# Second layer of a two-layer graph network: each quad of gathers also waits for a step of TensorE

## The chip, the cores and the metric

The kernel runs on one core of one Trainium2 chip. The metric is the device time of one execution in microseconds; the median of the runs counts. Five engines share the work: TensorE (matmuls, with its weight loads shown apart), VectorE, ScalarE, GpSimd and SyncE. GpSimd and SyncE, and ScalarE in some stages, also issue DMAs.

## The reference

Two graph layers, each with a residual and a layer norm, over 6250 nodes of 160 features (64 scalars and 32 vectors of three) and 200,000 edges sorted by `dst`. The change concerns the second layer, cut here to what matters:

```python
h = silu(edge_scalars @ (Wfc1 / 4)); w = h @ (Wfc2 / 8)          # 192 weights of each edge
f0 = x0 @ Wl1_0 ...; f1 = einsum('num,uv->nvm', x1, Wl1_1) ...   # per node: the table f
e0 = f0[edge_src]; e1 = f1[edge_src]                             # gathered per edge
mid0 = w0 * e0 * sh0; mid1 = w3 * einsum('eum,em->eu', e1, sh1) / sqrt(3)
mid2 = w1[:, :, None] * e0[:, :, None] * sh1[:, None, :]; mid3 = w2[:, :, None] * e1 * sh0[:, :, None]
n0, n1, n2, n3 = (segment mean of mid0..mid3 over edge_dst)
x = layernorm(x + sc + alpha * conv)                             # alpha, conv from n0..n3 and weights
```

## The kernel before

The first layer turns edges into messages, which GpSimd scatters to memory with indirect DMAs (L1026), and sums them. A node stage then makes the table `f` (one row of 160 numbers, 640 bytes, per node). The second layer starts near 3406 us and is what the change touches.

In the second layer edges go in order of `dst`. A quad is four tiles of 128 edges; two quads are a batch; four batches are one pass of the loop (`Fori`), which every engine has with its own instructions. There are 392 quads. Engines meet by counting semaphores alone:

- **GpSimd** (`gather`, L2303): for quad `n`, four indirect DMAs fetch the rows of `f` at `edge_src`, 128 rows each, into one of eight buffers `fg` (`RING = 2 * AHEAD = 8`). Ahead of them it waits until the product that last used this buffer is done (`reached(pool, s_msg, n - RING + 1)`) and, every second quad, until ScalarE has converted the indices (L2452). It has no other work in this layer.
- **TensorE** (`step`, called in order `j = 0, 1, 2, ...`, one step per quad): first `node_sums` of quad `j-3` (L2540, 32 small matmuls with 32 weight loads that sum products into nodes, and L2543), then `edge_weights` of quad `j` (L2527, into `ps_w`), and every second step the `hidden_layer` of the batch ahead (L2518); in some steps also transposes or products that finish a tile of nodes (L2553 to L2563). The last matmul of a step adds one to `s_step`. `edge_weights` of step `j` waits until product `j-2` is done (`s_msg`), as it reuses that half of `ps_w`; `node_sums` waits for product `j-3` and for earlier sums (`s_add`).
- **VectorE**: for each `j` it waits for the step (`stepped(dve, j)`), adds the node sums of quad `j-3` into place (`add`, L2358 to L2365), and then multiplies weights by gathered rows (`message`, L2350 and L2352, which waits for the landing `s_fg` of quad `j`); its last instruction adds one to `s_msg`. It also makes one-hot masks (L2326 to L2333) and finishes a tile of nodes every eighth quad.
- **ScalarE**: the activation of the hidden layer (L2444), index conversion, copies. **SyncE**: loads of edge attributes (L2234, L2239), stores.

`s_step` starts with one for the first hidden layer, so step `j` is done when it reaches `j + 2`; `stepped` says so:

```python
def stepped(engine, j):
    engine.wait_ge(s_step, j + 2)
```

Of the kernel before, what the change touches and what calls it, by code (L numbers as in the profile page):

```python
# [568 lines left out]
def gnn_kernel(nc, A, out, scratch):  # L569
# [14 lines left out]
    with outer:  # L584
# [39 lines left out]
        with nc.cleanup_on_exit(), ExitStack() as ctx:  # L624
# [15 lines left out]
            with ExitStack() as pro:  # L640
# [48 lines left out]
                with nc.Block() as block:  # L689
                    @block.sync  # L690
                    def _(sp):
                        flat_dst, flat_src = (A[n].rearrange("p t -> (p t)") for n in ("dst", "src"))
                        sp.wait_ge(s_blank, 2)
                        for tile, flat, s in ((src_t, flat_src, s_src_t), (dst_t, flat_dst, s_dst_t)):
                            sp.dma_start(tile[:, 0:FULL, :], flat[0:FULL * P * P].rearrange("(b p e) -> p b e", p=P, e=P)).then_inc(s, 16)
                            sp.dma_start(tile[0:REST, FULL, :], flat[FULL * P * P:].rearrange("(p e) -> p e", e=P)).then_inc(s, 16)
                        sp.dma_start(before[:, :], A["before"]).then_inc(s_made, 16)
                        sp.dma_start(pos_f[:, TILES - PAD_TILES:], A["pad_place"]).then_inc(s_made, 16)
                        sp.dma_start(group_no[:, :], A["group_no"]).then_inc(s_made, 16)
                        sp.dma_start(dst[:, :], A["dst"]).then_inc(s_dst, 16)  # L700
                        sp.dma_start(next_dst[:, :], A["next_dst"]).then_inc(s_next, 16)
                        sp.dma_start(first_i[:, :], flat_dst.rearrange("(o t e) -> o t e", o=1, e=P)[:, :, 0], allow_slow_non_contiguous=True).then_inc(s_first, 16)
# [1453 lines left out]
        with ExitStack() as ctx:  # L2156
# [58 lines left out]
            def place_of(v):  # L2215
                return v % 2 * 2 + v // 2

            def stepped(engine, j):
                engine.wait_ge(s_step, j + 2)

            def reached(engine, semaphore, value):
                if not isinstance(value, int) or value > 0:
                    engine.wait_ge(semaphore, value)

            with nc.Block() as block:
# [68 lines left out]
                @block.gpsimd  # L2294
                def _(pool):
                    def gather(t, i):
                        n = t * RING + i
                        reached(pool, s_msg, n - RING + 1)
                        if i % 2 == 0:
                            pool.wait_ge(s_index, t * AHEAD + i // 2 + 1)  # L2300
                        pool.sem_inc(s_begun, 1)
                        for v in range(QUAD):
                            nc.gpsimd.indirect_dma_start(out=fg[:, i, place_of(v), :], out_offset=None, in_=f_tab,  # L2303
                                                         in_offset=bass.IndirectOffsetOnAxis(ap=index[:, i // 2, i % 2 * QUAD + v:i % 2 * QUAD + v + 1], axis=0)).then_inc(s_fg[i], 16)

                    for i in range(RING):
                        gather(0, i)
                    with pool.Fori(1, ROUNDS) as t:
                        for i in range(RING):
                            gather(t, i)  # L2310
# [943 lines left out]
```

## Time and profile before

| what | us |
|---|---|
| median of 3 runs | 6467.52 (6462.7 to 6477.04) |
| the profiled execution | 6483.64 |
| its span, first to last instruction | 6481.9 |
| TensorE matmul busy, whole span | 4636.9 (72%) |
| VectorE busy | 4055.9 (63%) |
| GpSimd busy | 3123.5 (48%) |
| the gathers L2303, 1568 of them | 1557.7 busy, 1452.0 idle before them |

PE is TensorE's matmuls, PEld its weight loads, DVE VectorE, ACT ScalarE, POOL GpSimd, SP SyncE. A name with `q_` belongs to the second layer. "Idle before" a group is time in which its engine did nothing ahead of these instructions, put down to what ended it; "issue" means that the profile shows nothing that the engine waited for. Gathers move data outside the engines, and a landing is told by a semaphore.

### The profile page before, as it was taken

Reading aid. Unit: us, or ns where it says so; the run is one execution under the profiler, and the core shown is the slowest. Engines: PE = TensorE matmul, PEld = TensorE weight load, DVE = VectorE, ACT = ScalarE, POOL = GpSimd, SP = SyncE. Lnnn points to the kernel's source line nnn. Section 1 sums busy time; section 2 is a strip of 40 time slices with the busy share of each in tenths; the row PEclk is TensorE's granted clock in tenths of the full one; section 3 lists DMA queues with packets and bytes.
Section 4 is the critical chain, followed back from the end, with each engine's and each line's share of the span. In section 5 each row is a group of like instructions: output and inputs, shape, how many; then the busy total and the mean of one; then the engine's idle time right before and its main releaser. Section 6 shows DMA issues by size and latency. Waiting matters only on the chain. (4 is left out here: it accounts for less than half of the span.)

```text
span 6481.9 us, 111403 instructions
## 1 busy us (share of the span) xinstructions
PE 4636.9 (72%) x32521; PEld 3373.3 (52%) x32521; DVE 4055.9 (63%) x7309; ACT 1153.2 (18%) x3217; POOL 3123.5 (48%) x3249
## 2 busy tenths in 40 slices
PE   3777776777776777699795766666676666676765
PEld 2455555555554555599673444444444444444444
DVE  7877777877777765588563454455455545554554
ACT  0222222222222222100020111111111111111111
POOL 0566656655655656400025555555555554555552
PEclk7778778777777877799896777777777777777777
DMA  3333333333333333499532222222222221222221
GB/s 135 91 94 94 100 93 94 97 97 94 94 100 94 94 99 96 141 302 302 175 98 57 50 50 52 50 51 52 50 50 52 51 51 48 51 53 50 51 50 31
DMA packets 602396, 572.30 MB, mean 88 GB/s; under 512 B 183060, under 2 KB 491412, under 8 KB 602308
## 3 DMA queue, kind: packets, MB, share of 16 engines
q0 software_dynamic: 150528, 258.71, 14.5%
q1 hardware_dynamic: 414772, 227.28, 13.9%
q10 hardware_dynamic: 37008, 85.28, 4.0%
q8 instruction: 38, 0.62, 0.0%
q14 instruction: 50, 0.41, 0.0%
HBM read 412.44 MB, written 158.52 MB: 88 GB/s over the span
## 5 line engine op out<-in xcount | busy, mean ns | idle before, releaser
L2303 POOL DMA_INDIRECT q_fg<-f,q_index x1568 | 1557.7, 993 | 1452.0 <-DVE q_prod L2352 1005.7
L1026 POOL DMA_INDIRECT messages<-stage,place x1568 | 1510.4, 963 | 1027.1 <-ACT stage L1237 543.4
L2540 PE MATMUL q_ps_m<-q_prod,q_onehot_sh 128*32 128x160 f32 x12544 | 970.6, 377 | 611.3 <-issue 346.9
L1328 PEld LDWEIGHTS ps_m<-by_attr,turned 128*128 128x128 f32 x6272 | 1096.3, 226 | 278.8 <-issue 245.8
L1328 PE MATMUL ps_m<-by_attr,turned 128*128 128x160 f32 x6272 | 1203.2, 353 | 13.0 <-issue 7.2
L2365 DVE SCALAR_TENSOR_TENSOR q_sums<-q_ps_m,split_q,q_sums 128x161 f32 x784 | 301.6, 385 | 1435.7 <-issue 1389.4
L2540 PEld LDWEIGHTS q_ps_m<-q_prod,q_onehot_sh 128*32 128x32 f32 x12544 | 513.0, 132 | 993.4 <-issue 667.2
L2527 PE MATMUL q_ps_w<-q_wfc,q_hidden 64*128 64x192 f32 x3136 | 639.6, 453 | 310.2 <-issue 288.8
L1298 PE MATMUL ps_y<-w_xy,xt 32*128 32x256 f32 (+3 forms) x1176 | 480.8, 711 | 509.2 <-ACT xz L1209 266.1
L1237 ACT COPY stage<-ps_m 128x320 f32<-128x320 f32 x784 | 336.5, 435 | 1788.7 <-PE ps_m L1328 942.9
L2527 PEld LDWEIGHTS q_ps_w<-q_wfc,q_hidden 64*128 64x128 f32 x3136 | 401.6, 249 | 462.3 <-issue 440.1
L1118 DVE STREAM_TRANSPOSE by_attr<-by_node 128x2048 f32<-128x2048 f32 (+1 forms) x294 | 547.9, 1915 | 2.7 <-ACT by_node L1212 2.7
L2444 ACT ACTIVATE q_hidden<-q_ps_h 128x512 f32<-128x512 f32 x196 | 117.1, 597 | 2335.8 <-PE q_ps_f L2554 968.1
L1298 PEld LDWEIGHTS ps_y<-w_xy,xt 32*128 32x128 f32 (+1 forms) x1176 | 151.5, 239 | 670.2 <-ACT xz L1209 280.1
L1491 PE MATMUL ps_g<-rows_in,local 128*128 128x161 f32 x3328 | 458.9, 300 | 11.8 <-DVE local L1449 11.8
L1491 PEld LDWEIGHTS ps_g<-rows_in,local 128*128 128x128 f32 x3328 | 458.7, 190 | 13.0 <-DVE local L1449 13.0
L1109 DVE SCALAR_TENSOR_TENSOR masked<-ps_at,quarter,nat 128x2048 f32<-128x2048 f32 x196 | 460.8, 2351 | 7.0
L1112 DVE STREAM_TRANSPOSE turned<-masked 128x2048 f32<-128x2048 f32 x196 | 453.1, 2312 | 6.8
L2352 DVE TENSOR_TENSOR q_prod<-q_ps_w,q_fg 128x384 f32<-128x384 f32 x784 | 396.7, 548 | 0.0
L1212 ACT ACTIVATE by_node<-ps_y 128x256 f32<-128x256 f32 (+1 forms) x980 | 388.3, 483 | 17.7 <-PE ps_y L1298 17.7
L2518 PE MATMUL q_ps_h<-q_scal_t,q_wfc 128*128 128x128 f32 x1568 | 314.4, 359 | 33.3 <-issue 33.2
L1298 PE MATMUL ps_y<-w_z,xz 32*128 32x512 f32 (+1 forms) x392 | 223.8, 657 | 150.4 <-ACT by_node L1212 132.6
(245 smaller groups left out, 4252.9 us busy)
## 6 DMA issues: line engine op xcount, KB each, us to landing
nat<-in_edge_attr SPq DMA_DIRECT2D x392, 256.0 KB
rows_in<-messages ACTq DMA_DIRECT2D x208, 324.0 KB, 3.5
rows_in<-messages SPq DMA_DIRECT2D x208, 324.0 KB, 3.4
messages<-stage,place POOLq DMA_INDIRECT x1568
q_fg<-f,q_index POOLq DMA_INDIRECT x1568
messages<-zeros ACTq DMA_DIRECT2D x49, 324.0 KB, 2.2
q_a<-in_edge_attr SPq DMA_DIRECT2D x196, 64.0 KB
xw<-in_x SPq DMA_DIRECT2D x98, 80.0 KB
```

The source lines that it names most:

```text
L1026: nc.gpsimd.indirect_dma_start(out=msgs, out_offset=bass.IndirectOffsetOnAxis(ap=place[:, r, k:k + 1], axis=0), in_=stage[:, r, k, :], in_ ...
L1109: nc.vector.scalar_tensor_tensor(masked[:, :, :], at, quarter[:, half:half + 1], nat[:, :, :].rearrange("p t (j w) -> p (t j) w", w=32), A ...
L1112: nc.vector.transpose(turned[:, r, half, :], masked[:, :, :].rearrange("p t w -> p (t w)")).then_inc(s_turn, 1)
L1118: nc.vector.transpose(by_attr[:, r, :, c, :].rearrange("p k c h -> p c k h"), by_node[:, r, c, :]).then_inc(s_attr, 1)
L1212: nc.scalar.activation(by_node[:, r, c, b], bank[:, at:at + size].rearrange("p (b c) -> p c b", b=8), ACT.Copy, scale=factor).then_inc(s_e ...
L1298: return nc.tensor.matmul(bank[:, at:at + cols.stop - cols.start], source[rows, :], weights[rows, cols], start=True, stop=True, tile_posit ...
L1328: last = nc.tensor.matmul(ps_m[g % BANKS][:, k % 2 * D0:k % 2 * D0 + D0], turned[:, r, half, k * P:(k + 1) * P], by_attr[:, r, k, :, half] ...
L1491: last = nc.tensor.matmul(ps_g[u % BANKSZ][:, 0:W1_], local[:, u % RINGZ, j, :], rows_in[:, u % RINGZ, j, 0:W1_], start=(j == 0), stop=(j ...
L2303: nc.gpsimd.indirect_dma_start(out=fg[:, i, place_of(v), :], out_offset=None, in_=f_tab, in_offset=bass.IndirectOffsetOnAxis(ap=index[:, i ...
L2352: last = nc.vector.tensor_tensor(prod[:, h % 2, at, part, NS:D0].rearrange("p v (i u) -> p v i u", u=NV), w[:, :, c:c + NV].unsqueeze(2).b ...
L2527: last = nc.tensor.matmul(ps_w[:, g, half, b, 0:192], hidden[rows, par, 2 * g + b, :], wfc2[rows, :], start=True, stop=True, tile_position ...
L2540: nc.tensor.matmul(ps_m[strip, g, 0:D0], oh_sh[:, strip], prod[:, h % 2, g * QUAD + place_of(v), 1 if c < 3 else 0, :], start=(v == 0), st ...
```

## The change

For every quad from the fourth on (`n >= 3`), GpSimd waits for one more semaphore ahead of its four gathers: that TensorE has signalled step `n - 3`. The other two waits stay. Inside the loop `n` is a register expression, so the wait is there for every quad; of the eight quads ahead of the loop, the last five have it.

```diff
                         reached(pool, s_msg, n - RING + 1)
                         if i % 2 == 0:
                             pool.wait_ge(s_index, t * AHEAD + i // 2 + 1)
+                        if not isinstance(n, int) or n >= 3:
+                            stepped(pool, n - 3)
                         pool.sem_inc(s_begun, 1)
                         for v in range(QUAD):
                             nc.gpsimd.indirect_dma_start(out=fg[:, i, place_of(v), :], out_offset=None, in_=f_tab,
```

## Rows read from the trace of the kernel before

**Rows 1.** The page: busy time, share of the span and instructions of each engine.
```profile
PE 4636.9 (72%) x32521; PEld 3373.3 (52%) x32521; DVE 4055.9 (63%) x7309; ACT 1153.2 (18%) x3217; POOL 3123.5 (48%) x3249
```

**Rows 2.** Two stretches by engine: the second layer's steady part, the first layer.
```profile
core 0: us, PE busy (x) PEld busy (x) DVE busy (x) ACT busy (x) POOL busy (x), PEclk, DMA share, GB/s
...
3700.00:6390.00 2690.00, 1851.02 (x16795) 1241.74 (x16796) 1346.57 (x3232) 323.27 (x744) 1397.80 (x1404) 0.73 0.21 51
...
1000.00:2500.00 1500.00, 1098.70 (x4917) 792.58 (x4917) 1143.96 (x1267) 425.69 (x1288) 900.47 (x937) 0.79 0.36 95
```

**Rows 3.** Waits, 3700 to 6390: engine, line, for whom: us, times, longest.
```profile
DVE q_sums L2365 <- issue: 1245.6, 452, 12.6
POOL q_fg L2303 <- DVE q_prod L2352: 912.6, 201, 8.2
...
PE q_ps_m L2540 <- issue: 307.8, 492, 3.3
...
PE q_ps_w L2527 <- issue: 271.9, 403, 2.3
...
PE q_ps_m L2540 <- DVE q_sums L2365: 231.2, 67, 6.2
```

**Rows 4.** Timeline of GpSimd: start, duration, instruction, idle time before it and its end.
```profile
5019.68 0.95 POOL L2303 DMA_INDIRECT q_fg<-f,q_index  x1 [2.55 <-DVE q_prod L2352]
...
5033.46 0.95 POOL L2303 DMA_INDIRECT q_fg<-f,q_index  x1 [0.30 <-issue]
5042.50 0.95 POOL L2303 DMA_INDIRECT q_fg<-f,q_index  x1 [8.09 <-DVE q_prod L2352]
...
5051.66 0.94 POOL L2303 DMA_INDIRECT q_fg<-f,q_index  x1 [4.37 <-DVE q_prod L2352]
...
5074.23 0.95 POOL L2303 DMA_INDIRECT q_fg<-f,q_index  x1 [7.73 <-DVE q_prod L2352]
...
5096.57 0.95 POOL L2303 DMA_INDIRECT q_fg<-f,q_index  x1 [0.31 <-issue]
```

**Rows 5.** Short stretches by engine, columns as in rows 2.
```profile
5021.00:5024.10 3.10, 3.08 (x47) 2.73 (x46) 3.07 (x7) 0.88 (x3) 2.49 (x3) 1.00 0.29 76
5024.10:5028.00 3.90, 1.31 (x3) 0.56 (x3) 3.18 (x8) 0.00 (x0) 2.98 (x4) 0.82 0.32 69
...
5032.00:5036.00 4.00, 0.95 (x2) 0.73 (x3) 0.00 (x0) 0.00 (x0) 1.90 (x2) 0.50 0.24 61
...
5037.20:5041.20 4.00, 4.00 (x46) 2.98 (x46) 1.87 (x6) 0.00 (x0) 0.00 (x0) 0.62 0.00 0
...
5044.00:5049.00 5.00, 0.00 (x0) 0.00 (x0) 2.33 (x9) 0.00 (x0) 2.69 (x3) 0.81 0.37 82
5049.00:5053.30 4.30, 4.07 (x42) 2.85 (x43) 3.85 (x11) 3.69 (x5) 1.33 (x2) 0.50 0.00 1
5053.30:5057.00 3.70, 3.70 (x46) 2.87 (x46) 2.56 (x5) 1.00 (x4) 2.79 (x4) 0.92 0.28 68
...
5086.10:5098.50 12.40, 7.25 (x37) 2.16 (x35) 3.16 (x8) 0.00 (x0) 8.98 (x9) 0.72 0.28 68
```

**Rows 6.** Waits of TensorE in the first layer, 1000 to 2500 us.
```profile
PE ps_y L1298 <- issue: 10.9, 7, 7.1
```

**Rows 7.** Timeline of TensorE and VectorE; columns as in rows 4.
```profile
5037.24 2.36 PE L2540 MATMUL q_ps_m<-q_prod,q_onehot_sh 128*32 128x160 f32 x32
...
5040.68 1.01 DVE L2352 TENSOR_TENSOR q_prod<-q_ps_w,q_fg 128x384 f32<-128x384 f32 x2
...
5041.81 1.29 PE L2540 MATMUL q_ps_m<-q_prod,q_onehot_sh 128*32 128x160 f32 x32
...
5043.03 0.92 PE L2527 MATMUL q_ps_w<-q_wfc,q_hidden 64*128 64x192 f32 x8
...
5098.52 0.76 PE L2540 MATMUL q_ps_m<-q_prod,q_onehot_sh 128*32 128x160 f32 x3 [0.98 <-issue]
```

**Rows 8.** Timeline at the two ends of the second layer.
```profile
3431.28 1.65 PE L2527 MATMUL q_ps_w<-q_wfc,q_hidden 64*128 64x192 f32 x8 [2.03 <-issue]
...
6433.25 1.01 DVE L2352 TENSOR_TENSOR q_prod<-q_ps_w,q_fg 128x384 f32<-128x384 f32 x2
```

## The prediction

> **What bounds the kernel now.** I read the busy times of the page first [rows 1]: no engine is full (TensorE 72%, VectorE 63%, GpSimd 48%), so shares decide nothing and the second layer has to be read by itself. Its steady stretch, 3700 to 6390 us [rows 2], holds 1404 gathers, which is 351 quads, so a quad (one step of TensorE) takes 2690 / 351 = 7.66 us. What a step costs each engine: GpSimd four gathers of 0.95 us with 0.30 between them [rows 4], 5.0 us; VectorE 1346.6 / 351 = 3.8 us busy; TensorE 1851 / 351 = 5.3 us busy, in (16795 + 16796) / 351 = 96 matmuls and weight loads [rows 2]. Nobody needs 7.66.
>
> The waits of the stretch [rows 3] say where the rest goes. GpSimd waits 912.6 us for the products of VectorE: its ring of eight buffers is full, so gathers are not late. VectorE idles 1245.6 us ahead of its sums on "issue"; the releaser isn't seen, but in the code the wait for TensorE's step stands there. TensorE idles 307.8 + 271.9 us inside groups of matmuls for nothing the profile shows, and only 231.2 us for VectorE. So the late one is TensorE, mostly by stalls without a partner.
>
> The gathers in order of time [rows 4] and TensorE's counts in short stretches [rows 5] show when it stalls. Sixteen gathers make a round of some 31 us (5042.50 to 5074.23): four, a rest, twelve without a rest, and 8 us of rest. In the run of twelve that began at 5019.68, TensorE issues 47 + 46 instructions in the 3.1 us from 5021, and then 3 + 3 and 2 + 3 in stretches of 4 us. It is back at full pace at 5037.24 [rows 7] (46 + 46 in 4 us [rows 5]), soon after the last gather ended (5034.41) and the traffic went to zero. A second run repeats it: 46 + 46 in the 3.7 us from 5053.3. A third crawls faster, 37 + 35 in 12.4 us. I read it as a reserve of about 92 instructions that TensorE can run while gathers flow and that fills only when they rest. That is an inference; no row names the resource. Against it stands the first layer, where GpSimd's scatters are under way and traffic flows at 95 GB/s, and TensorE's largest idle on "issue" is 10.9 us in 1500 [rows 2, 6]; but it issues only 4917 + 4917 instructions there, 6.6 per us against 12.5 here.
>
> **The change, part by part.** Nothing is removed. GpSimd gets one more wait per quad from the fourth on, 389 in all. The wait instruction itself I cost at nothing, as its bookkeeping can run ahead while the engine spends 5.0 us on a quad. Between gathers GpSimd rests 0.30 us where it waits for nothing [rows 4]; if the cover is gone, one such gap more a quad is the upper bound, 389 x 0.30 = 117 us. Behind the wait stand this quad's four gathers and all later ones (GpSimd has no other work in this layer); VectorE's product waits for those, and through it TensorE.
>
> What the wait does is shorten GpSimd's lead. Before, quad n starts when product n-8 is done. After, it starts when step n-3 is done, which is always later: that step's own matmuls waited for product n-5. When TensorE stalls in step j, GpSimd has quads up to j+2 to go on with, and no longer up to j+7. It comes to rest sooner, and the end of step j starts it again at once. Before, VectorE's product had to come first, some 4.4 us behind the step (full pace returned at 5037.24 as the step ended, product over at 5040.68 + 1.01 = 5041.69 [rows 7]).
>
> I work out one turn of the new pattern from the end of step j, which releases quad j+3.
> (a) Wake-up: product over at 5041.69, gather at 5042.50: 0.8 us, taken for the new wait too.
> (b) TensorE ends step j+1 within about the 5.0 us of that quad: 2.1 us for a short step at full clock (5041.81 to 5043.95 [rows 7]), 5.3 in the mean, stalls in it. That releases quad j+4: eight gathers in a row, 10.0 us.
> (c) From the last gather's end to TensorE at pace: 5034.41 to 5037.24 is 2.8 us, 5097.52 to 5098.52 is 1.0 [rows 4, 7]. I take 2.0.
> (d) What is left of step j+2 then. Two steps are 192 instructions. The traffic comes 0.8 us (a) and 1.4 us after the step (1 GB/s up to 5053.3 with a gather issued at 5051.66 [rows 4, 5]); in these 2.2 us TensorE runs about 60, as 32 matmuls with 32 loads take 2.36 us after a stall, at half clock (0.50 in it, 0.62 in the 4 us behind it [rows 5, 7]). The reserve is 92. The crawl then lasts 10.0 - 1.4 + 2.0 - 3.6 = 7 us at 1.25 to 5.8 instructions per us [rows 5], 9 to 41; I take 20. Left: 192 - 60 - 92 - 20 = 20. Sixteen take 0.92 us at full clock [rows 7], so some 1.9 at half: 2.0 us.
> The turn is 0.8 + 10.0 + 2.0 + 2.0 = 14.8 us for two steps, **7.4 us a step**.
>
> TensorE's waits for VectorE go in this pattern: product j is over 4.4 us after step j, and TensorE asks for it in step j+2. Landing stays hidden: a quad released at the end of step j is needed after step j+3, more than a turn later, against 5.0 us of issue and 1.4 us to the bytes.
>
> Sum: from step 0 at 3431.28 to the last product at 6433.25 + 1.01 [rows 8] is 3003 us. After: three steps at either end without gathers beside them at the mean 5 us, 30 us, and 386 at 7.4, 2856: 2886 us, **117 us less**. The profiled execution took 6483.6 us (span 6481.9 and 1.7 around it), 16 us more than the median of the runs, 6467.5. So 6483.6 - 117 - 16 = 6351, say **6350 us**. Break-even is a pace of 2973 / 386 = 7.70.
>
> Ends: with nothing left over the turn is 12.8, 6.4 a step: 2500 us, -503. With the crawl at its slowest (31 left, 3.1 us) and (c) at 2.8 the turn is 16.7, 8.35 a step: 3253, +250. For the clock I take no gain: each restart comes at half clock, as now.
>
> **A rule against it.** The argument rests on stalls that end as the gathers' traffic ends [rows 4, 5, 7]. The Trainium skill, "SBUF — State Buffer", section "SBUF: two separate sides", says that DMA traffic and the engines reach this memory by disjoint ports and cannot slow each other there. By that rule the gathers' data would not be what holds TensorE, and the time would stay near 6467. The trace neither names the place nor rules this out.
>
> **The rivals.**
> (1) *The gathers are innocent: the change does not do what it seems to.* The stalls come by themselves about every 31 us and the gathers only pile up beside them. GpSimd needs 4 x 5.0 = 20 us of the 30.6 us of four steps, so the lost lead is not missed: 7.66 a step, 6467 us, as long as steps between stalls stay above 5.0 us. For it: the unnamed resource and the quiet first layer. Against it: two runs of twelve of two end 1.0 to 2.8 us before TensorE's return.
> (2) *One quad per turn: slower.* If the reserve fills only in part in the 4 us of quiet of a turn, step j+1 does not end before GpSimd has run dry, and every step pays a turn alone: 0.8 + 5.0 + 2.0 + about 1 = 8.8 us; 30 + 386 x 8.8 = 3427, +424, 6890 us. For it: rests of up to 8.09 us now, and none so long after. Against it: after 2.55 us of rest (5019.68) 93 instructions ran at once. It decides where two steps take over 15.4 us; between that and 16.7 lies the milder slower case, two quads with the slowest crawl.
> (3) *The stalls go.* Short runs never empty the reserve: in the run of four at 5042.50 no "issue" stall is to be seen. Then GpSimd sets the pace, 5.0 + 0.8 = 5.8 us, up to the 6.4 of the lower end: 2269 to 2500 us, 5735 to 5965 us. Against it: 92 + 60 is less than two steps, and TensorE issued nothing at all from 5044 to 5049, beside that run [rows 5]: its waits for VectorE (longest 6.2 us [rows 3]) fell there.
>
> **How the numbers follow.** Forecast, two quads a turn at 7.0 to 7.65 a step (6200 to 6450 us): 0.40. Under 7.0, rival 3 with it: 0.19. Rival 1, or a balance within 0.2% (13 us, about what a measurement of this kernel can tell from no change): 0.10. Two quads a turn with a slow crawl, 7.75 to 8.35: 0.20. Rival 2: 0.11. So faster 0.59, same 0.10, slower 0.31. The range leaves out about 1 in 10 at each side: 6090 (6.73 a step) to 6640 (8.15). The forecast's own is 6200 to 6450.
>
> **What would show it.** Right: GpSimd's wait ahead of gathers is for TensorE's step and no longer for VectorE's product; gathers come in runs of 8, not 4 and 12; rests are 4 to 5 us, not 2.5 to 8; TensorE's crawls last up to 7 us, not 12; its 231 us for VectorE nearly go. Wrong: crawls of 10 us or more every 31 us (rival 1); runs of four, a crawl in each (rival 2); no crawl at all (rival 3); or VectorE waiting for a gather's landing.

## The result and the profile after

The changed kernel takes 6135.5 us (median of 8 runs, 6119.58 to 6145.76) against 6465.11 (8 runs, 6450.15 to 6487.85) for the kernel before on the same chip: a ratio of 0.9486, 95% interval 0.9467 to 0.9504. That is 330 us less. The direction was forecast and the range held the time, but the forecast was 117 us less: the gain is nearly three times as large. The forecast's own range, 6200 to 6450, does not hold the time; it fell into the case of under 7.0 us a step, which stood at 0.19.

The profiled execution took 6159.86 us (span 6158.1). All of the gain is in the second layer. Its two ends are in these rows of TensorE and VectorE; columns as in [rows 4].

```profile
3432.54 1.65 PE L2529 MATMUL q_ps_w<-q_wfc,q_hidden 64*128 64x192 f32 x8 [2.03 <-ACT q_hidden L2446]
...
6109.04 1.01 DVE L2354 TENSOR_TENSOR q_prod<-q_ps_w,q_fg 128x384 f32<-128x384 f32 x2
```

From 3432.54 to 6109.04 + 1.01 it is 2677.5 us, where [rows 8] gave 3003: 325 us less, and the whole profiled execution is 324 us shorter. (In the changed kernel the lines of this layer stand two further down: the gathers at L2305, node sums L2542, edge weights L2529, hidden layer L2520, sums L2367, products L2352 and L2354.)

The page's groups for the gathers, the node sums and VectorE's sums: busy and mean ns of one, then the idle time ahead of them and what ended most of it.

```profile
L2305 POOL DMA_INDIRECT q_fg<-f,q_index x1568 | 1543.6, 984 | 1161.3 <-issue 539.6
...
L2542 PE MATMUL q_ps_m<-q_prod,q_onehot_sh 128*32 128x160 f32 x12544 | 799.5, 366 | 434.7 <-DVE q_sums L2367 239.6
L2367 DVE SCALAR_TENSOR_TENSOR q_sums<-q_ps_m,split_q,q_sums 128x161 f32 x784 | 301.8, 385 | 1136.3 <-issue 1042.1
```

The steady stretch and the first layer by engine, columns as in [rows 2].

```profile
3700.00:6060.00 2360.00, 1671.92 (x16494) 1194.98 (x16494) 1310.92 (x3166) 318.49 (x731) 1351.48 (x1372) 0.77 0.24 57
1000.00:2500.00 1500.00, 1094.47 (x4910) 788.19 (x4910) 1148.07 (x1269) 425.80 (x1288) 899.14 (x937) 0.79 0.36 96
```

1372 gathers are 343 quads, so a step takes 2360 / 343 = 6.88 us; it was 7.66, and 7.40 was forecast. The first layer is as it was. Of the 0.78 us a step, TensorE's busy time gives 0.40 (1851 / 351 = 5.27 before, 1672 / 343 = 4.87 now, at a granted clock of 0.73 and 0.77) and its idle time 0.38 (2.39 to 2.01).

The waits of that stretch: engine, line, for whom, us in total, times, longest; to be held against [rows 3].

```profile
DVE q_sums L2367 <- issue: 917.3, 370, 9.3
...
POOL q_fg L2305 <- issue: 481.3, 1135, 7.7
...
PE q_ps_m L2542 <- DVE q_sums L2367: 207.1, 95, 6.6
POOL q_fg L2305 <- remote: 201.8, 100, 2.4
PE q_ps_w L2529 <- issue: 188.0, 295, 1.6
POOL q_fg L2305 <- PE q_ps_f L2556: 187.9, 53, 7.9
PE q_ps_m L2542 <- issue: 171.2, 275, 4.8
...
PE q_ps_h L2520 <- issue: 96.9, 132, 1.8
...
POOL q_fg L2305 <- PE q_ps_w L2529: 68.9, 25, 3.2
...
POOL q_fg L2305 <- DVE q_prod L2354: 10.7, 35, 0.3
```

GpSimd's 912.6 us for the products [rows 3] have become 10.7, as forecast. In their place it waits for TensorE: 187.9 and 68.9 us are put down to matmuls that can end a step, and the "issue" and "remote" rows hide more of the same (the records of the semaphores, below, show a step's signal 0.8 us ahead of the end of every rest looked at). TensorE's wait for VectorE, which was to go nearly to nothing, is still 207.1 us.

GpSimd in order of time, one turn of the new pattern:

```profile
5004.21 0.94 POOL L2305 DMA_INDIRECT q_fg<-f,q_index  x1 [2.48 <-PE q_ps_w L2529]
...
5010.90 0.95 POOL L2305 DMA_INDIRECT q_fg<-f,q_index  x1 [1.98 <-issue]
...
5019.74 0.98 POOL L2305 DMA_INDIRECT q_fg<-f,q_index  x1 [0.30 <-issue]
5025.94 0.94 POOL L2305 DMA_INDIRECT q_fg<-f,q_index  x1 [5.23 <-PE q_ps_h L2520]
...
5032.59 0.94 POOL L2305 DMA_INDIRECT q_fg<-f,q_index  x1 [1.96 <-remote]
```

Four gathers from 5004.21, a rest of 1.98; eight from 5010.90, a rest of 5.23; four from 5025.94, a rest of 1.96. Counted over 3700 to 5700 us of both traces, with the mean length of a run and of the rest behind it (over 20 runs of other lengths in each are left out):

| kernel | runs of gathers | a full turn | us a step |
|---|---|---|---|
| before | 63 of 4: 4.90 + 3.37; 53 of 12: 15.32 + 7.22 | 30.8 us, 4 quads | 7.70 |
| forecast | all of 8: 10.0 + 4.8 | 14.8 us, 2 quads | 7.40 |
| after | 106 of 4: 4.72 + 1.91; 78 of 8: 10.20 + 3.82 | 20.65 us, 3 quads | 6.88 |

The turn after is one run of each kind; weighted by how many there were it gives 6.86.

TensorE beside that turn, in short stretches:

```profile
5012.90:5014.60 1.70, 1.28 (x29) 0.95 (x30) 1.55 (x4) 0.00 (x0) 1.14 (x2) 1.00 0.22 56
5015.10:5022.30 7.20, 2.80 (x10) 1.97 (x10) 4.86 (x13) 0.00 (x0) 4.31 (x5) 0.66 0.26 65
5023.00:5029.10 6.10, 6.10 (x65) 4.65 (x65) 2.85 (x10) 1.56 (x4) 2.55 (x3) 0.62 0.16 36
5029.20:5031.60 2.40, 0.48 (x3) 0.24 (x3) 0.31 (x1) 2.37 (x3) 1.12 (x2) 1.00 0.27 66
5031.60:5036.20 4.60, 4.52 (x61) 3.68 (x64) 2.29 (x7) 0.93 (x3) 2.83 (x3) 1.00 0.15 38
```

In the run of eight it falls from 29 matmuls in 1.7 us to 10 in 7.2. In the run of four it stalls too (3 in 2.4 us), but the rest that begins at 5030.63 brings it back within 1.1 us: 61 in the 4.6 us from 5031.60. I count as a crawl a stretch of over 3 us in which TensorE starts its instructions more than 0.6 us apart without waiting for a semaphore (such gaps less than 2 us from each other joined). From 3700 to 5700 us there were 67 of 10.2 us in the mean before and 73 of 6.1 after: 684 us of crawl have become 442. Such counts depend on how a wait for a semaphore is told apart in the records: another way gives 77 of 10.0 us before and 77 of 6.4 after, and 17 for the 11 of e14, so only large differences between them are read here.

### The profile page after: what moved, and what is told of

Same layout as the page of the kernel before. It is cut to its first block and busy times, and to the rows that moved or that the text cites. A ratio compares the mean times of both kernels' runs of the same rounds, so it can differ in the third digit from the quotient of the medians.

```text
span 6158.1 us, 111691 instructions
## 1 busy us (share of the span) xinstructions
PE 4469.7 (73%) x32521; PEld 3340.9 (54%) x32521; DVE 4048.2 (66%) x7309; ACT 1152.3 (19%) x3217; POOL 3106.1 (50%) x3249
## 5 line engine op out<-in xcount | busy, mean ns | idle before, releaser
L2305 POOL DMA_INDIRECT q_fg<-f,q_index x1568 | 1543.6, 984 | 1161.3 <-issue 539.6
L2542 PE MATMUL q_ps_m<-q_prod,q_onehot_sh 128*32 128x160 f32 x12544 | 799.5, 366 | 434.7 <-DVE q_sums L2367 239.6
L2367 DVE SCALAR_TENSOR_TENSOR q_sums<-q_ps_m,split_q,q_sums 128x161 f32 x784 | 301.8, 385 | 1136.3 <-issue 1042.1
L2542 PEld LDWEIGHTS q_ps_m<-q_prod,q_onehot_sh 128*32 128x32 f32 x12544 | 483.5, 130 | 700.3 <-issue 374.8
L2529 PE MATMUL q_ps_w<-q_wfc,q_hidden 64*128 64x192 f32 x3136 | 595.8, 434 | 227.4 <-issue 212.8
L2529 PEld LDWEIGHTS q_ps_w<-q_wfc,q_hidden 64*128 64x128 f32 x3136 | 376.5, 237 | 363.6 <-issue 323.1
L2520 PE MATMUL q_ps_h<-q_scal_t,q_wfc 128*128 128x128 f32 x1568 | 330.9, 353 | 135.3 <-issue 109.2
L2354 DVE TENSOR_TENSOR q_prod<-q_ps_w,q_fg 128x384 f32<-128x384 f32 x784 | 396.7, 547 | 0.0
L2520 PEld LDWEIGHTS q_ps_h<-q_scal_t,q_wfc 128*128 128x128 f32 x1568 | 268.2, 247 | 216.8 <-issue 213.6
```

The lines of the kernel that those rows point to most:

```text
L2354: last = nc.vector.tensor_tensor(prod[:, h % 2, at, part, NS:D0].rearrange("p v (i u) -> p v i u", u=NV), w[:, :, c:c + NV].unsqueeze(2).b ...
L2367: nc.vector.scalar_tensor_tensor(at, ps_m[:, g, 0:W1_], split_q[:, c, bass.ds(j, 1)], at, ALU.mult, ALU.add).then_inc(s_add, 1)
L2520: last = nc.tensor.matmul(ps_h[:, a * P:a * P + P], wfc1[:, a, :], scal_t[:, par, :], start=True, stop=True)
L2529: last = nc.tensor.matmul(ps_w[:, g, half, b, 0:192], hidden[rows, par, 2 * g + b, :], wfc2[rows, :], start=True, stop=True, tile_position ...
L2542: nc.tensor.matmul(ps_m[strip, g, 0:D0], oh_sh[:, strip], prod[:, h % 2, g * QUAD + place_of(v), 1 if c < 3 else 0, :], start=(v == 0), st ...
```

## What the experiments showed

All ratios are to the kernel before, run beside the experiment on the same chip. Crawls are counted over 3700 to 5700 us throughout, and paces taken there too. The chips differ: the kernel before took 6363 to 6476 us on them, while the kernels without or with few gathers (e1, e8, e10, e13) took 5407 to 5451. So paces and crawls compare only roughly between rows, and a ratio carries over to another chip only roughly: the change itself gave 0.9486 and, as e5, 0.9529.

| run | what it is | ratio, 95% interval | crawls, mean us | us a step |
|---|---|---|---|---|
| e1 | no gathers | 0.8505 (0.8469 to 0.8540) | 0 | 5.13 |
| e8 | plain loads by SyncE instead | 0.8523 (0.8497 to 0.8549) | 0 | 5.12 |
| e10 | plain loads by GpSimd instead | 0.8407 (0.8379 to 0.8435) | 0 | 5.12 |
| e9 | gathers of 32 bytes a row | 0.9974 (0.9959 to 0.9990) | 64, 9.5 | 7.71 |
| e13 | one gather in four | 0.8503 (0.8473 to 0.8533) | 0 | 5.12 |
| e5 | the change once more | 0.9529 (0.9492 to 0.9567) | | |
| e2 | step two back | 0.9569 (0.9523 to 0.9615) | 65, 6.1 | 6.83 |
| e3 | step four back | 0.9573 (0.9533 to 0.9614) | 64, 6.3 | 6.77 |
| e4 | product four back | 0.9991 (0.9971 to 1.0011) | 65, 9.8 | 7.47 |
| e6 | sums behind the step three back | 0.9959 (0.9941 to 0.9977) | 110, 5.6 | 7.46 |
| e7 | middle of the step three back | 0.9349 (0.9314 to 0.9383) | 52, 5.2 | 6.45 |
| e11 | fill after each quad | 0.9542 (0.9511 to 0.9573) | 31, 5.5 | 6.83 |
| e14 | short fill after each gather | 0.9518 (0.9481 to 0.9555) | 11, 4.7 | 6.65 |
| e18 | shorter fill after each gather | 0.9950 (0.9933 to 0.9967) | 74, 8.5 | 7.64 |
| e15 | long fill after each second quad | 0.9647 (0.9612 to 0.9681) | 90, 5.5 | 6.94 |
| e16 | fill after each two gathers | 0.9731 (0.9697 to 0.9764) | 0 | 7.08 |
| e12 | e7 with e11's fill | 0.9273 (0.9243 to 0.9303) | 45, 5.2 | 6.48 |
| e17 | e7 with e14's fill | 0.9312 (0.9295 to 0.9329) | 50, 5.0 | 6.52 |

(For e1, e8, e10 and e13 the pace is that of 3700 to 5200 us, as their layer ends sooner: 1500 us by 28,078 matmuls and loads in e1, at 96 a step.)

### Do the gathers cause the stalls? e1, e8, e10, e9, e13

```diff
-                        for v in range(QUAD):
-                            nc.gpsimd.indirect_dma_start(out=fg[:, i, place_of(v), :], out_offset=None, in_=f_tab,
...
+                        pool.sem_inc(s_fg[i], 16 * QUAD)
```

> The kernel before with the second layer's gathers left out (the buffers are filled once with ones, GpSimd raises the landing semaphore itself), so its output is not the reference's. Theory G (gathers in flow make TensorE crawl): no crawl is left, TensorE's idle time on issue nearly goes, the pace falls from 7.66 to about 4.4 to 5.0 us a step, what VectorE needs; 392 x 2.7 to 3.2 = 1060 to 1250 us less, 5220 to 5400 us. Rival I (the stalls come by themselves about every 31 us): crawls of some 10 us every four steps stay, pace 7 us or more, 6200 us or more.

Without gathers TensorE's longest "issue" wait there is 0.4 us and the kernel is 15% faster, a little less than its theory G had expected (5416 us against 5220 to 5400). The waits of e1, 3700 to 5200 us, are those of a TensorE that waits for VectorE alone:

```profile
PE q_ps_m L2539 <- DVE q_sums L2364: 401.5, 147, 6.0
...
DVE q_sums L2364 <- issue: 279.2, 184, 2.8
```

So rival 1, the innocent gathers, is false. e8 keeps their bytes and lets SyncE load them plainly, four loads of 128 neighbouring rows for each quad with the same buffers and waits:

```diff
+                            sp.dma_start(fg[:, i, place_of(v), :], f_tab[(i * QUAD + v) * P:(i * QUAD + v + 1) * P, :]).then_inc(s_fg[i], 16)
```

> The kernel before with the gathers replaced by plain loads of the same size from SyncE (four of 128 rows of 640 bytes per quad, always the same rows of f, same ring, same waits), so its output is not the reference's; GpSimd has nothing to do in this layer. Theory T (the traffic itself holds TensorE up): crawls stay, ratio 0.95 to 1.02. Theory S (what GpSimd does for an indirect DMA holds TensorE up): crawls vanish, pace near that without gathers, ratio 0.85 to 0.88.

The same in e10, with GpSimd as the issuer:

```diff
-                            nc.gpsimd.indirect_dma_start(out=fg[:, i, place_of(v), :], out_offset=None, in_=f_tab,
...
+                            pool.dma_start(fg[:, i, place_of(v), :], f_tab[(i * QUAD + v) * P:(i * QUAD + v + 1) * P, :]).then_inc(s_fg[i], 16)
```

> The kernel before, but each gather becomes a plain load of 128 neighbouring rows that GpSimd issues (the rows are not the reference's): the transfers of e8, issued by the other engine. Theory, any DMA that GpSimd writes out holds TensorE: crawls of several us, ratio between 0.93 and 1.0, nearer 1.0 if GpSimd takes about 1 us for one as it does for a gather. Rival, only the indirection holds it: no crawl, ratio 0.845 to 0.86 as in e8.

And e9 keeps the gathers and takes the bytes away, 8 numbers of a row for 160:

```diff
-                            nc.gpsimd.indirect_dma_start(out=fg[:, i, place_of(v), :], out_offset=None, in_=f_tab,
+                            nc.gpsimd.indirect_dma_start(out=fg[:, i, place_of(v), 0:8], out_offset=None, in_=f_tab.rearrange("r (k w) -> (r k) w", w=8),
```

> The kernel before, but each gathered row brings 8 numbers instead of 160 (the table is read as rows of 8, so the rows are not the reference's; the other 152 columns are set to one once). As many gathers, as many rows, 1/20 of the bytes. Theory, the work of a gather on GpSimd holds TensorE, whatever it moves: crawls of 8 to 12 us as before, some 90 in the steady stretch, ratio 0.98 to 1.0. Rival, the bytes of rows fetched from all over the table hold it (the plain loads of e8 came from neighbouring rows): no crawls, TensorE waits for VectorE, ratio near e8's 0.852.

The stretch from 3700 to 5200 us in e8, columns as in [rows 2]:

```profile
3700.00:5200.00 1500.00, 1082.26 (x14067) 846.05 (x14065) 1119.26 (x2708) 273.00 (x625) 0.00 (x0) 0.83 0.31 76
```

The same stretch in e10:

```profile
3700.00:5200.00 1500.00, 1080.56 (x14066) 844.83 (x14067) 1123.30 (x2713) 273.01 (x625) 623.93 (x1174) 0.84 0.30 76
```

GpSimd's plain loads in e10, in order of time:

```profile
5001.99 2.12 POOL L2303 DMA_DIRECT2D q_fg<-f  x4 [5.47 <-DVE q_prod L2351]
5004.53 2.13 POOL L2303 DMA_DIRECT2D q_fg<-f  x4 [0.41 <-issue]
```

In e9, the stretch from 3700 to 5700 us:

```profile
3700.00:5700.00 2000.00, 1384.27 (x12451) 928.35 (x12452) 999.69 (x2401) 238.52 (x548) 1026.33 (x1038) 0.72 0.09 10
```

And 5 us inside one of e9's crawls:

```profile
5028.00:5033.00 5.00, 3.17 (x13) 0.80 (x12) 0.00 (x0) 0.00 (x0) 3.73 (x5) 0.54 0.10 3
```

e8 and e10 move 76 GB/s, more than the 51 of the kernel before [rows 2], and TensorE issues 14,066 matmuls in 1500 us with no crawl. e9 moves 10 GB/s, in the crawl shown 3, and there TensorE gets 13 matmuls done in 5 us (before: 3 in 3.9 to 37 in 12.4 [rows 5]). e10's ratio lies even under what its rival expected, but its time, 5451 us, is about that of e8, 5434; it is the kernel before that took 6471 us on the one chip and 6381 on the other. A gather and a plain load of GpSimd both make 48 packets, so their number does not tell the two apart. So it isn't the bytes, and it isn't GpSimd as an issuer: a plain load costs GpSimd 0.53 us (2.12 for four) and holds nobody. Of what was tried, it is the indirect DMA itself. (The plain loads took neighbouring rows and the gathers scattered ones; a gather of neighbouring rows was not run.) The prediction read the end of the traffic and the end of a stall as one thing [rows 4, 5]; what ended at that moment were the gathers.

The Trainium skill, "SBUF — State Buffer", section "SBUF: two separate sides", which the prediction held against itself, says that DMA traffic and engines can't slow each other in that memory. For the data the runs agree (e8, 76 GB/s and no crawl). The forecast drawn from it, a time near 6467, failed, because what holds TensorE isn't the data.

The Trainium skill, "DMA: Bandwidth & Descriptors", section "SWDGE vs HWDGE vs iDMA", says that for every DMA issued by GpSimd, direct or indirect, software there writes the descriptors into rings in SBUF. If that writing by itself held TensorE, e10 would be as e9; it measured 0.8407 against 0.9974.

e13 issues one gather for a quad in place of four:

```diff
-                        for v in range(QUAD):
+                        for v in range(1):
```

> The kernel before with one gather for each quad in place of four; the other three tiles of a buffer are set to one once and never gathered (the output is not the reference's). Theory, a gather holds TensorE in proportion to the time that GpSimd spends on it: 0.95 us of work in a step, never twelve in a row without a rest, no crawl over 3 us, ratio 0.85 to 0.88. Rival, it is enough that gathers are about: crawls stay, ratio over 0.92.

0.8503, no crawl: one gather in a step costs TensorE nothing that can be measured, with GpSimd 19% busy (278 of the 1500 us from 3700). How many there are or how densely they follow each other decides; e14 and e18 below tell the two apart.

### Is it the lead? e2, e3, e4

```diff
-                        if not isinstance(n, int) or n >= 3:
-                            stepped(pool, n - 3)
+                        if not isinstance(n, int) or n >= 2:
+                            stepped(pool, n - 2)
```

(e3 the same with 4.)

> The changed kernel with the wait on step n-2 in place of n-3. Theory G (run length decides): runs of four with a rest after each, crawls shorter still, 6.4 to 6.8 us a step, 5950 to 6110 us; only if the landing comes too late (0.8 + 5.0 + 2 us after step n-2, against two steps) does it turn slower. Theory R (the gain came from starting on the end of the step and no longer on VectorE's product): same as the changed kernel, 6135 within 20 us. Rival O (one quad per turn is the worst case): over 6400.

> The changed kernel with the wait on step n-4. Theory G (run length decides): runs of up to twelve come back in part, crawls of 6 to 10 us, 7.1 to 7.5 us a step, 6220 to 6380 us. Theory R (start on the step decides): 6135 within 20 us.

e4 takes the kernel before and shortens the lead to four with VectorE's product, without the step:

```diff
-                        reached(pool, s_msg, n - RING + 1)
+                        reached(pool, s_msg, n - 4 + 1)
```

> The kernel before with the ring wait tightened: quad n starts when product n-4 is done (before: n-8), with no wait on TensorE's step. Theory G (the short lead decides, whoever gives the signal): most of the gain, 6130 to 6280 us. Theory R (the signal decides): GpSimd still has to wait for VectorE's product after every stall, so little or nothing is gained, 6400 us or more.

Leads of two, three and four give the same (0.9569, 0.9573 and, in e5 below, 0.9529: the intervals overlap), and a lead of four by itself gives nothing (0.9991, runs of 4 and 12 as before). "What the wait does is shorten GpSimd's lead" is refuted. What acts in these four is who gives the signal, and so when.

> The changed kernel once more, beside the others of this call. The kernel before ran at 6366 us beside the last four runs and at 6465 us when the change was timed, so ratios carry over and times do not. Both theories: ratio to before 0.945 to 0.96.

### Which moment? e6 and e7

e6 waits for VectorE's sums behind the step, e7 for a signal that TensorE gives within the step, behind the node sums:

```diff
-                            stepped(pool, n - 3)
+                            pool.wait_ge(s_add, (n - 5) * 2)
```

> The changed kernel with the start of quad n moved from the end of step n-3 to the end of VectorE's two sums behind that step (s_add), some 2.8 us later, and still some 1.6 us ahead of the product. Theory R (what counts is how soon after the step that frees it GpSimd starts): the gain shrinks in proportion, ratio 0.97 to 0.99. Rival P (only a signal of TensorE locks the phases): no gain, ratio 0.995 or more. Rival L (any start ahead of the product does): ratio 0.945 to 0.96.

```diff
-                            node_sums(k - 2 + g, (h - 2 + g) % AHEAD, 1 - g, 0)
+                            node_sums(k - 2 + g, (h - 2 + g) % AHEAD, 1 - g, 0).then_inc(s_mid, 1)
...
-                            stepped(pool, n - 3)
+                            pool.wait_ge(s_mid, n - 5)
```

> The changed kernel with the start of quad n moved from the end of step n-3 to the end of that step's node sums, 1 to 4 us earlier. Theory R: rests get shorter again, ratio 0.91 to 0.945. Rival O (rests have become so short that TensorE's reserve does not fill): ratio above the changed kernel's, 0.96 or more.

GpSimd in e6, in order of time:

```profile
5002.41 0.94 POOL L2307 DMA_INDIRECT q_fg<-f,q_index  x1 [4.93 <-DVE q_sums L2369]
...
5017.48 0.94 POOL L2307 DMA_INDIRECT q_fg<-f,q_index  x1 [4.34 <-DVE q_sums L2369]
```

The waits of e6 from 3700 to 5700 us:

```profile
POOL q_fg L2307 <- DVE q_sums L2369: 625.7, 138, 5.1
...
PE q_ps_m L2544 <- issue: 424.1, 831, 1.1
...
PE q_ps_m L2544 <- DVE q_sums L2369: 49.1, 70, 1.6
```

This is the turn that the prediction worked out for the change: all 133 runs in the stretch are of eight gathers, 10.27 us long with 4.67 of rest behind them, 14.94 us for two steps (forecast 14.8); crawls of 5.6 us (forecast up to 7); and TensorE's wait for VectorE nearly gone, 49.1 us. It gains 0.4%, less than the 1 to 3% of its theory R. That 14.94 and 14.8 agree is luck, as the parts do not. Of its 170 rests in the quads 40 to 379, the last 0.80 us are nearly always GpSimd's waking; in 92 of them another 2.8 us lie between the last recorded signal of a step and the end of VectorE's sums, and only 1.14 (mean) between the last gather and that signal. The forecast had 0.8 for the waking, 4.0 for TensorE and nothing for the sums.

What the change does differently is in the records of the semaphores. It has 231 rests in the quads 40 to 379. Every one ends 0.79 to 0.80 us behind a recorded signal of a step, also where the profile's rows call the wait "issue" or "remote"; 179 of them are shorter than 2.6 us. The signal was late: 46% of the recorded ones came over 1 us behind the modelled end of their step's last matmul (44% before, none in e1, where the median is 0.02 us). So after a run of four, GpSimd stops for a signal that comes only when the gathers have ended: in the 179 short rests 1.14 us (median) behind the end of the last gather. Then GpSimd goes on: 1.9 us of rest, and TensorE is free again. In e6 the sums that release the second quad are done while the first quad's gathers still run (in the turn shown at 5004.91, its fourth gather ending at 5007.11), so no short rest arises, and GpSimd stops only once, after eight.

e7 has more of these rests and shorter ones (122 runs of 4 with 1.82 us behind them, 82 of 8 with 2.39), and is faster than the change, 0.9349.

### Is it the rests? e11, e14, e18, e15, e16

These have no signal of TensorE. In the kernel before, GpSimd fills part of an unused buffer, which keeps it from the next gather.

```diff
+                        if not isinstance(n, int) or n >= 1:
+                            pool.wait_ge(s_junk, n)
+                        pool.sem_inc(s_rest, 1)
+                        nc.gpsimd.memset(junk[:, 0:1024], 0.0).then_inc(s_junk, 1)
```

> The kernel before with no signal of TensorE, but after the four gathers of a quad GpSimd fills 1024 columns of an unused buffer, which keeps it from the next gather for an estimated 1 to 2 us. Theory, what gains is how the gathers are broken up, and TensorE recovers in any rest: no run over 4, crawls under 7 us, ratio 0.94 to 0.98 though GpSimd has more to do. Rival, only a start at the right moment of a step gains: crawls come where they came before, ratio 0.99 to 1.02, or more if the fill itself holds up VectorE.

At least 1.13 us now lie between one quad's last gather and the next one's first (1.9 in the mean, as GpSimd still waits for products), and the time falls as with the change (0.9542), though GpSimd has 0.97 us more to do for a quad. So rests gain without any signal of TensorE, and e6's rival P, by which only such a signal can gain, is false though its ratio came true.

e14 puts 256 columns behind every gather, e18 64, e15 2048 behind every second quad, e16 1024 behind every two gathers:

```diff
+                            nc.gpsimd.memset(junk[:, 0:256], 0.0).then_inc(s_junk, 1)
```

> As e11, but the fill is cut in four: 256 columns after each gather, about as much rest for each quad in all. Theory, the free time of GpSimd counts in sum: 0.945 to 0.965 as in e11's 0.954. Rival, a rest has to be about as long as e11's 1 us before TensorE recovers: crawls stay, 0.98 to 1.02.

> As e14, but each fill has 64 columns, an estimated 0.1 us, so that a gather starts about as soon after the one ahead as in the kernel before (0.30 us). Theory, only the free time between gathers counts: crawls of 8 to 10 us as before, 0.985 to 1.005. Rival, any other instruction between two gathers breaks what holds TensorE: 0.95 to 0.965 as e14.

> As e11, but one fill of 2048 columns after every second quad: as much rest in all, runs of eight gathers, half as many rests. Theory, the sum of the rest counts: 0.945 to 0.965. Rival, how long a run is between two rests counts, and eight gathers in a row overrun TensorE's reserve: crawls about as in e6 (5 to 6 us, one for each run), 0.975 to 1.0.

> As e11, but a fill of 1024 columns after every two gathers, twice as much rest. GpSimd then needs about 7.3 us for a quad (6.0 in e11). Theory, twice the rest frees TensorE of its crawls, and GpSimd becomes the bound at 7.2 to 7.4 us a step: 0.96 to 0.985, crawls nearly gone. Rival, a better broken run still gains in sum: 0.93 to 0.955.

GpSimd in e14:

```profile
5000.97 0.33 POOL L2310 MEMSET q_junk<- 128x256 f32 x1
5001.47 0.95 POOL L2305 DMA_INDIRECT q_fg<-f,q_index  x1 [0.16 <-issue]
```

TensorE in e14, 1.5 us later:

```profile
5002.93 0.44 PE L2546 MATMUL q_ps_m<-q_prod,q_onehot_sh 128*32 128x160 f32 x3 [0.26 <-issue]
5003.67 0.48 PE L2546 MATMUL q_ps_m<-q_prod,q_onehot_sh 128*32 128x160 f32 x5 [0.30 <-issue]
5004.39 0.49 PE L2546 MATMUL q_ps_m<-q_prod,q_onehot_sh 128*32 128x160 f32 x4 [0.23 <-issue]
```

GpSimd in e18:

```profile
5000.21 0.17 POOL L2310 MEMSET q_junk<- 128x64 f32 x1
5000.52 0.95 POOL L2305 DMA_INDIRECT q_fg<-f,q_index  x1 [0.15 <-issue]
```

TensorE in e18 at the same time:

```profile
4998.89 0.47 PE L2546 MATMUL q_ps_m<-q_prod,q_onehot_sh 128*32 128x160 f32 x1 [0.24 <-issue]
4999.61 0.43 PE L2546 MATMUL q_ps_m<-q_prod,q_onehot_sh 128*32 128x160 f32 x1 [0.24 <-issue]
5000.35 0.46 PE L2546 MATMUL q_ps_m<-q_prod,q_onehot_sh 128*32 128x160 f32 x1 [0.32 <-issue]
```

In e18 a gather starts 0.32 us after the last one ended (0.17 and 0.15), as before the change (0.30 [rows 4]), and the time is as before but for half a per cent. In e14 it is 0.49 (0.33 and 0.16), and TensorE, which gets on in beats some 0.72 us apart, does three to five matmuls in a beat instead of one. So it is free time that counts and not another instruction in between, and 0.17 us of it after each gather is worth 4.8 against 0.5%. A rest need not be 1 us long (e14's rival is false). Rests of the same sum gain less, 3.5%, when eight gathers stand between them: e15 lies at the edge of its first theory, with as many crawls as the second expected.

e16 shows the other end. No crawls are left, and GpSimd is now the one that is late (waits from 3700 to 5700 us):

```profile
DVE q_prod L2357 <- DMA q_fg<-f,q_index: 642.8, 240, 3.9
...
PE q_ps_m L2547 <- DVE q_sums L2372: 504.8, 141, 6.6
...
PE q_ps_w L2534 <- DVE q_prod L2359: 216.2, 125, 3.0
...
DVE q_sums L2372 <- issue: 162.5, 283, 1.6
```

VectorE waits for the gathers to land, TensorE waits for VectorE, its products among them, and the pace is GpSimd's: 2 x (0.95 + 0.30 + 0.95 + 1.14) = 6.7 us by the shortest gathers and fills, 7.08 measured.

### Both together: e12 and e17

The signal of e7 with the fill of e11 (e12) and with that of e14 (e17):

```diff
+                            pool.wait_ge(s_mid, n - 5)
...
+                        nc.gpsimd.memset(junk[:, 0:1024], 0.0).then_inc(s_junk, 1)
```

> The start of e7 (the middle of the step three back) and the fill of e11 after each quad. Theory, rests of any kind help: runs of 4 alone, ratio 0.90 to 0.93, below e7's 0.935. Rival, the rests that e7's wait makes are enough and the fill only adds GpSimd time: 0.935 to 0.97.

> The start of e7 (the middle of the step three back) with e14's fill of 256 columns after each gather. Theory, the two gains add in part, since one bounds how many gathers follow each other and the other thins them: 0.90 to 0.925, crawls over 3 us nearly gone as in e14. Rival, what is left is GpSimd's and TensorE's own pace and the fill only takes time: 0.925 to 0.945, as e7 and e12.

0.9273 and 0.9312 against e7's 0.9349, and the 50 crawls of e17 contradict its first theory. The two ways hardly add up: e7, e12 and e17 ran on three chips, and 0.8% or less between them is little more than the change itself differs from chip to chip (0.9486 and 0.9529); in time e7 is the shortest (5959, 6005 and 6031 us). So these three are the fastest versions here that still gather every row, some 7% under the kernel before, and their order is not shown.

## Why the prediction was right in direction and wrong in size

- **TensorE is late, by stalls that the gathers cause.** Right: e1 against before, 0.8505. That the stalls end with the traffic was an accident of when both end: e9 has hardly any traffic and the same stalls.
- **A reserve that fills only while gathers rest.** As a description it held (full pace, then a crawl, then full pace after a rest); a fixed number of 92 instructions did not: with 0.49 us between gathers TensorE gets on at several times the crawl's pace beside them (e14). The runs don't name the resource.
- **The change shortens the lead.** Wrong as a reason to gain. Leads of two to four are alike, and e4's short lead gains nothing. That the direction came true is in part luck: the argument starts from the lead, and the turn of 14.8 us, where it runs (e6), gains 0.4%.
- **The end of the step starts GpSimd at once, 4.4 us sooner than the product.** Right, and it is this part by which the change gains: e4 (product), e6 (sums), the change (step, e5) and e7 (inside the step) are 0.9991, 0.9959, 0.9529 and 0.9349. That it works by the short rests it makes is what e11 to e18 show.
- **(a) Wake-up 0.8 us.** Right: 0.80.
- **(b) TensorE ends step j+1 within the 5.0 us of the quad, so eight gathers run in a row.** This step failed. Less than half of the runs are of eight (78, beside 106 of four); after the others GpSimd ran dry, as the signal of the step came only behind the gathers under way, 1.11 us in the mean after a run of four.
- **(c) and (d), 2.0 us to full pace and 2.0 us of left-over.** (c) was about right for runs of eight: 2.2 us in the mean from the last gather's end until TensorE runs 12 instructions in 1 us. (d) failed: the signal comes 0.8 us after that, not 2.0. (By its own rate, sixteen in 1.9 us, the 20 left-over instructions would even have been 2.3.) So the rest behind a run of eight is 3.82 us instead of 4.8, and such a turn 14.02 instead of 14.8, 7.01 a step. A quad by itself costs 4.72 + 1.91 = 6.63 us, not the 8.8 that rival 2 put on it.
- **The sum.** 386 x (7.40 - 6.88) = 201 us is nearly all of the 209 by which the sum for the layer (2886 us) missed (2677.5). By these means (d) makes 386 x (7.40 - 7.01) = 150 of it and the runs of four (b) the other 50.
- **No gain from the clock.** Missed: it rose from 0.73 to 0.77, and TensorE's busy time fell by 0.40 us a step. This is part of the 0.78, not beside it. Had all busy time gone with the clock, it would give 5.27 x (1 - 0.73 / 0.77) = 0.27 of the 0.40, an estimate; the rest goes with the crawls, in which a matmul is counted as busy for long (2.80 us for 10 in the run of eight above, 1.29 us for 32 at full pace [rows 7]).
- **TensorE's 231 us for VectorE go.** Wrong for the change (207.1), right for e6 (49.1), where runs are all of eight as forecast.
- **The extra wait costs nothing.** Its instructions cost no more than before where GpSimd doesn't rest (0.30 between quads).
- **Rivals.** 1 fell with e1. 2 and 3 each hold half: single-quad turns do come, but at 6.63 us; crawls go, but only in part (684 us in 260 steps, 442 in 290: 2.6 and 1.5 us a step), so that the pace lies between the lower end, 6.4, and the forecast, in the part that the prediction gave to rival 3.

So two steps failed. In the pattern it was (b), eight gathers in every run; in microseconds it was mostly (d), the work left over when TensorE is back, 0.8 us instead of 2.0. The prediction had TensorE's return, its left-over work and GpSimd's waking follow one another in every rest. Behind a run of four TensorE is back at pace after 0.4 us in the mean, the signal is there after 1.11, and the rest closes after 1.91. Why less was left over than (d) had worked out from a reserve of 92 instructions stays open.

## What to carry to other kernels

When an engine stalls for nothing the profile names, look at what another engine does at that moment and not only at what it moves: take away the bytes and the instructions separately, as e8 to e10 do, before building on either. A wait that looks like a loss on a busy queue can gain by spacing that queue's work; try the spacing by itself (an idle fill is enough), and price short rests apart from long ones. And where a wait is to be freed by the very engine that the waiting one holds up, follow the signal in the semaphore records, as the matmul rows can show a step as done 1 us and more before its signal.

## What the runs showed of the hardware that was not expected

- Indirect gathers of GpSimd, 128 rows each and 0.30 us apart, slow TensorE to one matmul in 0.7 to 2 us (10 in 7.2 us in the run of eight above, 2 in 4.0 [rows 5]); with 32 bytes a row as much as with 640 (e9: 0.9974). Plain loads of the same size from GpSimd or SyncE don't (0.8407, 0.8523).
- The effect depends steeply on the free time between two gathers: 0.32 us, 74 crawls; 0.49 us, 11 (e18, e14).
- A step's signal is late too: 44 to 46% come more than 1 us behind the modelled end of the last matmul with gathers, none without.
- What these gathers and TensorE's instructions have in common stays open. The first layer's scatters are indirect as well, with TensorE hardly stalled [rows 2, 6]. They too mostly come 0.30 us apart, in runs of 4 to 15, so spacing does not explain the difference; TensorE issues half as many instructions per us there, which wasn't tried by itself.
